# A graph layer on one core: the bias addition placed later on GpSimd, and the order of VectorE's additions

**Profiler page.** How to read it: one execution, slowest core, us unless ns; L and a number is a source line. 1 busy time by engine, 2 the same in 40 slices (tenths; PEclk the granted TensorE clock), 3 DMA queues, 4 the chain that set the end, 5 groups by cost and what they waited for, 6 DMA issues and landing times. The chain is left out here.

```text
span 633.4 us, 14616 instructions
## 1 busy us (share of the span) xinstructions
PE 523.4 (83%) x4089; PEld 463.2 (73%) x4089; DVE 503.9 (80%) x1418; ACT 352.3 (56%) x1103; POOL 435.4 (69%) x447
## 2 busy tenths in 40 slices
PE   1119999997997988998998898979798897988971
PEld 0118999987886978877877786969697786877861
DVE  8814877776775867687888889898999988988986
ACT  5526767764664554665556565656555564555640
POOL 6735787777777777777778777887887858571200
PEclk9999999998999888999999899999989998999985
DMA  6969677664666857877897697977979878877423
GB/s 171 277 159 188 137 172 146 145 128 118 140 152 113 169 117 147 153 147 145 158 159 147 136 179 138 168 136 144 167 153 147 156 129 158 151 152 136 84 35 64
DMA packets 237151, 92.24 MB, mean 146 GB/s; under 512 B 216584, under 2 KB 222858, under 8 KB 236974
## 3 DMA queue, kind: packets, MB, share of 16 engines
q1 hardware_dynamic: 223628, 84.44, 67.3%
q0 software_dynamic: 12544, 6.45, 7.2%
q10 hardware_dynamic: 900, 0.41, 0.3%
HBM read 71.60 MB, written 14.41 MB: 136 GB/s over the span
## 5 line engine op out<-in xcount | busy, mean ns | idle before, releaser
L150 POOL DMA_INDIRECT xg<-in_x_dram,src_idx x368 | 348.2, 946 | 111.5 <-issue 110.6
L878 PE MATMUL bank<-w_bd,spread 128*128 128x128 f32 x1764 | 226.0, 285 | 5.9 <-DVE placed L632 5.4
L878 PEld LDWEIGHTS bank<-w_bd,spread 128*128 128x128 f32 x1764 | 215.6, 200 | 10.1 <-DVE placed L632 9.7
L653 DVE TENSOR_TENSOR agg<-agg,bank 128x99 f32 (+4 forms) x392 | 112.6, 287 | 47.8 <-DVE agg L653 31.0
L620 DVE SCALAR_TENSOR_TENSOR spread<-bank,maps 128x1024 f32<-128x1024 f32 x98 | 119.8, 1222 | 35.6 <-ACT spread L779 23.9
L890 PE MATMUL bank<-placed,onehot 128*128 128x198 f32 (+4 forms) x784 | 127.9, 302 | 20.0 <-DVE agg L653 19.3
L890 PEld LDWEIGHTS bank<-placed,onehot 128*128 128x128 f32 x784 | 108.6, 193 | 25.9 <-issue 11.8
L802 ACT ACTIVATE onehot<-iota_row,minus_plane 128x128 f32<-128x128 f32 x392 | 126.4, 409 | 0.0
L774 ACT ACTIVATE sq<-bank 128x128 f32<-128x128 f32 x98 | 27.2, 277 | 145.2 <-PE bank L860 144.2
L530 POOL TENSOR_TENSOR node<-node,bias 128x512 f32<-128x512 f32 x49 | 62.7, 1279 | 44.1 <-PE bank L900 43.4
L928 PE MATMUL bank<-root_t,nrelu 128*128 128x128 f32 x392 | 58.1, 293 | 24.4 <-DVE node L674 24.4
(11 more groups left out here) (107 smaller groups left out, 551.5 us busy)
## 6 DMA issues: line engine op xcount, KB each, us to landing
maps<-basis_maps SPq DMA_DIRECT2D x392, 128.0 KB
node<-in_x_dram SPq DMA_DIRECT2D x48, 256.0 KB, 5.9
out_dram<-node SPq DMA_DIRECT2D x48, 256.0 KB, 3.5
xg<-in_x_dram,src_idx POOLq DMA_INDIRECT x368
agg<-zeros SPq DMA_DIRECT2D x1, 5120.0 KB, 22.0
basis_maps<-maps_r SPq DMA_DIRECT2D x1, 1024.0 KB
basis_maps<-maps_r SPq DMA_DIRECT2D x1, 512.0 KB
attr_r<-in_edge_attr_dram ACTq DMA_DIRECT2D x1, 384.0 KB
```

What stands on the lines that cost most here:

```text
L150: return nc.gpsimd.indirect_dma_start(out=rows, out_offset=None, in_=x, in_offset=bass.IndirectOffsetOnAxis(idx, 0)).then_inc(landed, 16)
L653: nc.vector.tensor_tensor(a, a, ps_win[t][:, 0:win * CW], ALU.add).then_inc(S["win_added"], 1)
L878: last = nc.tensor.matmul(ps_msg[:, 0:GT * C], spread[g % 2][:, n, :], w_bd[:, k, :], start=(n == 0), stop=(n == K - 1))
```

**Timings so far.**

| what | value |
|---|---|
| median of 3 runs | 637.17 us (636.98 to 637.81) |
| the profiled execution | 635.17 us |
| span of its records | 633.4 us |
| TensorE busy | 523.4 us (83%) |
| VectorE busy | 503.9 us (80%) |
| ScalarE busy | 352.3 us (56%) |
| GpSimd busy | 435.4 us (69%), issue of gathers not counted |
| VectorE busy, 150 to 250 us | 72.09 us |
| VectorE busy, 250 to 350 us | 80.79 us |
| VectorE busy, 350 to 450 us | 90.34 us |
| VectorE busy, 450 to 550 us | 89.96 us |

**Computes.**

```python
h = jnp.maximum(_layernorm(x, axis=-1), 0.0)
messages = jnp.einsum('ek,ei,kio->eo', basis, h[src], weight)
out = zeros.at[dst].add(messages)
degree = zeros.at[dst].add(1)
out = out / jnp.maximum(degree, 1.0)[:, None]
out = out + h @ root_w.T + root_b
return x + out
```

**Modification.** The bias addition waits for the root addition (`summed`) where it waited for the turned nodes, stands behind the gathers of up to ten groups past the front and at the latest of the group before the close, and the root addition no longer waits for it. The last block's mean, which was made into a tile of its own and added later, is made and added in one operation; that operation waits for the bias. The small operations `invert` and `scale_mask` are put between the additions of the windows.

```diff
-BIAS_LAG = 5
+BIAS_LAG = 10
...
-                return [c for c, s in enumerate(fronts) if min(max(s + BIAS_LAG, EARLY), GRP - 1) == g]
+                return [c for c, s in enumerate(fronts) if min(max(s + BIAS_LAG, EARLY), closes[c] - 1, GRP - 1) == g]
...
                         def add_bias(c):
-                            pool.wait_ge(T["xt"], c + 1)
+                            pool.wait_ge(T["summed"], c + 1)
...
                         def add_root(c):
                             dve.wait_ge(T["part"], c + 1)
-                            dve.wait_ge(T["biased"], c + 1)
...
-                            nc.vector.tensor_tensor(
-                                blocks(last_mean[:], CB - DIRECT), sums_of(c)[:, DIRECT:CB, 0:C],
-                                pv_rdeg[:, DIRECT:CB].unsqueeze(2).broadcast_to([P, CB - DIRECT, C]), ALU.mult
-                            ).then_inc(T["last_mean"], 1)
+                            last = slice(DIRECT * C, CC)
+                            dve.wait_ge(T["biased"], c + 1)
+                            nc.vector.scalar_tensor_tensor(
+                                out=node[c % RING][:, last], in0=sums_of(c)[:, DIRECT, 0:C], scalar=pv_rdeg[:, DIRECT:CB],
+                                in1=node[c % RING][:, last], op0=ALU.mult, op1=ALU.add).then_inc(T["last_closed"], 1)
 
                         def add_mean(c):
                             nodes = node[c % RING]
-                            dve.wait_ge(T["summed"], c + 1)
                             dve.wait_ge(T["mean"], c + 1)
                             nc.vector.tensor_tensor(nodes[:, 0:DIRECT * C], nodes[:, 0:DIRECT * C], pv_mean, ALU.add
                                                     ).then_inc(T["closed"], 1)
-                            dve.wait_ge(T["last_mean"], 2 * c + 1)
-                            nc.vector.tensor_tensor(nodes[:, DIRECT * C:CC], nodes[:, DIRECT * C:CC], last_mean[:], ALU.add
-                                                    ).then_inc(T["last_mean"], 1)
...
                             if s in summing:
                                 add_root(summing[s])
-                            if mid:
-                                invert(s - 1)
                             if s in close:
 
                                 dve.wait_ge(T["mean"], close[s] + 1)
-                                dve.wait_ge(T["last_mean"], 2 * close[s] + 1)
+                                dve.wait_ge(T["last_closed"], close[s] + 1)
+
                             if old:
                                 add_window(s - 3, 0, starts[0])
                             if mid:
-                                scale_mask(s - 1)
+                                invert(s - 1)
                             if old:
                                 add_window(s - 3, 1, starts[1])
+                            if mid:
+                                scale_mask(s - 1)
                             if old:
                                 add_window(s - 3, 2, starts[2])
```

More of the change, by code:

```diff
@@ L450, in build_gnn @@
             deg = tmp("deg", [P, CB])
-            last_mean = tmp("last_mean", [P, (CB - DIRECT) * C])
             ps_xc, ps_n, ps_msg, ps_root = bank[0][:, 0:P], bank[1], bank[3], bank[6]
@@ L468, in build_gnn @@
                 "xt", "xt_out", "xc", "sq", "relu", "var", "std", "std_up", "rstd", "root", "biased", "part", "summed",
-                "deg", "rdeg", "mean", "last_mean", "closed")}
+                "deg", "rdeg", "mean", "closed", "last_closed")}
             landed = [sem(f"landed{s}") for s in range(SLOTS)]
@@ L563, in store_nodes @@
                             sp.wait_ge(T["closed"], c + 1)
-                            sp.wait_ge(T["last_mean"], 2 * (c + 1))
+                            sp.wait_ge(T["last_closed"], c + 1)
                             sp.dma_start(blocks_view(out, c), node_view(c)).then_inc(stored[slot], 16)
@@ L688, in invert_degree @@
                             if c:
-                                dve.wait_ge(T["last_mean"], 2 * c)
+                                dve.wait_ge(T["last_closed"], c)
                             nc.vector.reciprocal(pv_rdeg, deg[:]).then_inc(T["rdeg"], 1)
```

**Predicted.** GpSimd was taken to bound the kernel from about 85 to 350 us, then VectorE, about 90% busy. The sum was 637.2 - 8 (GpSimd running less ahead) - 6 (VectorE's 11, less 5 for TensorE) = 623 us, range 613 to 634.

**Effect.** New time over old: 0.964, so faster.

The changed kernel took 614.1 us (median of 4 runs, 612.78 to 618.4) against 637.08 us before (636.81 to 637.81): a ratio of 0.964, 95% interval 0.960 to 0.969. The profiled run of the changed kernel is its slowest, 618.4 us with a span of 616.7 us, so the two traces show 16.7 us of the 23.0 us.

The account below looks back on a forecast made before the run.

Parts of the forecast that it names:

- GpSimd's lead: From about 85 to 350 us: GpSimd need run about 1.5 groups less ahead, at 5.2 us each, saving 8 us once.
- What is freed is its lead: Step claiming the moved bias leaves GpSimd's gather rate unchanged and only shortens how far ahead it must run, 8 us once.
- The rest of the 22.0 us reappears as waits for the gathers: VectorE's 22.0 us of waits for the bias before the root addition: beyond the 8 us saved, they return as gather waits.
- The way to be slower that I had named: Transposition waiting for late gathers stalls TensorE at each step's head, losing about 5.5 us more: 642 us; chance of slower 0.08.
- VectorE's shorter step: Where VectorE sets the step, some 42 of 101 steps: fewer addition waits about 8 us, one-operation last mean about 3 us.
- my discount for TensorE: Of the 11 us gained in steps that VectorE sets, TensorE, nearly as busy, takes back 5.

**Why the prediction was right in its direction and too small.**

The measured 614.1 us lie within the range that I gave (613 to 634 us) but 9 us under the value; I had forecast 14 us of gain, and 23 us came. That the range still held the time, by 1.1 us, is in part luck: no term of my sum and none of my reasons was the head start described below.

**The main cause** of the measured gain, 637.08 to 614.1 us, is that the bias addition no longer stands in GpSimd's queue where it both holds the gathers back and is wanted soon by VectorE. With the bias moved alone, and VectorE's order as before, the kernel took 621.05 us against 636.93 us, 15.9 us less (about 18 us by the ratio 0.971); with VectorE's part alone, the reordered additions and the fused last mean, it took 634.84 us, 2.1 us less.

**GpSimd's lead: right in kind, mis-sized.** I had said that the gathers set the pace from about 85 to 350 us, that their rate would not change, and that the distance between a gather and its use would shrink by about 1.5 groups of edges, 8 us once. The rate did not change (77 and 76 gathers from 150 to 250 us). From the last gather of group 51 (of 98) to its transposition it was 9.4 us before and 4.3 us after, 5.1 us or one group less, and over groups 36 to 60 the mean fell by 5.3 us. So this term was too large.

**GpSimd's head start: the missing term.** "What is freed is its lead" was the step that failed: the same waits also made the gathers late. In the kernel before, GpSimd waited 2.52 and 5.50 us for the first two chunks to be turned before it could add their bias. My sum had no term for these 8 us; I counted GpSimd as without slack only from about 85 us on. But because it has no slack from there on, its late start stays in the queue and is paid after 125 us. In the changed kernel the gathers of group 9 end 10.5 us earlier, and the last gather of group 51 is still 9.6 us earlier. Two runs show that this is a cause. With waits for the first two chunks alone put back into the changed kernel (2.58 and 7.20 us in its trace) it took 625.71 us, some 11.7 us of its gain gone. With the first six bias additions placed two groups later in the kernel before, and all else as it was, it took 629.43 us against 635.54 us, with the distance between gather and use of group 51 unchanged at 9.4 us. The first is about half of the gain, the second a quarter; the parts do not simply add up.

**"The rest of the 22.0 us reappears as waits for the gathers": right.** 11.2 us of them stand before the transposition. The way to be slower that I had named, late gathers that stall TensorE at the head of each step, did not come to weigh: TensorE waited 35.0 us in all for the transposition, against 28.8 us before. That an earlier use alone is not enough was shown by placing the bias three groups past the front instead of five: the wait before the root addition fell from 22.0 us to nothing, but GpSimd was held 16.4 us at the start, 21.1 us of waits for gathers came, and the kernel took 634.44 us against 636.93 us.

**TensorE's clock: not foreseen.** In the kernel before, a wait of 5.55 us for the bias left TensorE idle for 4.64 us, and it came back at the lower clock. TensorE in the timeline of the kernel before, around 205 us:

```profile
203.78 2.12 PE L890 MATMUL bank<-placed,onehot 128*128 128x99 f32 x8 [4.64 <-DVE agg L653]
...
207.19 3.94 PE L878 MATMUL bank<-w_bd,spread 128*128 128x128 f32 x18
```

And the same kernel in stretches (us, busy time of PE, PEld, DVE, ACT and POOL, granted clock, DMA share, GB/s):

```profile
195.00:200.00 5.00, 4.06 (x35) 3.78 (x34) 1.69 (x5) 3.31 (x12) 3.78 (x5) 1.00 1.14 172
200.00:205.00 5.00, 1.22 (x5) 1.05 (x6) 1.85 (x8) 0.00 (x0) 4.22 (x5) 0.90 0.11 20
205.00:210.00 5.00, 4.27 (x19) 4.03 (x20) 4.55 (x16) 1.70 (x7) 3.78 (x5) 0.50 0.48 120
```

From 205 to 210 us the granted clock is 0.50 (1.2 of 2.4 GHz), and the 18 matmuls of one step's messages take 3.94 us, where most steps take 2.17 us at full clock. So a wait of VectorE cost TensorE more than the wait's own length. From 75 to 255 us the mean granted clock rose from 0.94 in the kernel before to 0.99 in the changed one, in these rows in that order:

```profile
75.00:255.00 180.00, 164.12 (x1314) 150.79 (x1313) 130.96 (x395) 107.56 (x360) 140.59 (x146) 0.94 0.69 141
75.00:255.00 180.00, 168.90 (x1414) 155.10 (x1413) 143.63 (x414) 116.33 (x388) 140.99 (x146) 0.99 0.75 150
```

The lead does not need the higher clock. With only the first six additions moved the clock stayed at 0.94 there, and VectorE's spreading for group 36, one operation per step, still started 8.3 us earlier than before. With the bias moved alone the clock was 0.97, and the spreading for group 48 started 16.5 us earlier, against 15.6 us in the changed kernel. How much of the rest is the clock's was not separated by a run.

**VectorE's shorter step: the waits right, the yield near what I said only on top of the moved bias.** I had counted about 20 us of waits between additions to go, 11 us of gain in the late steps and 6 us after a discount for TensorE. 19.6 us of waits went (31.0 to 11.4 us), and the two operations became one (19.0 to 14.8 us, 0.30 us each where I had said 0.2 us). Alone the part gave 2.1 us; on top of the moved bias it gave some 5 to 7 us (0.971 to 0.964 of the time before, 621.05 to 614.1 us). In the traces it comes by losing less, not by gaining late: from group 64 to group 95 the lead over the kernel before fell from 15.8 to 14.0 us in the changed kernel, and from 16.1 to 11.2 us with the bias moved alone. No run shows my discount for TensorE. One reason why the late steps gained nothing is in the rows. A late step of the changed kernel in the timeline:

```profile
575.22 0.67 DVE L672 TENSOR_TENSOR node<-node,bank 128x512 f32<-128x512 f32 x1
...
575.97 1.27 POOL L529 TENSOR_TENSOR node<-node,bias 128x512 f32<-128x512 f32 x1 [5.62 <-DVE node L672]
...
576.65 0.63 DVE L610 TENSOR_TENSOR scaled<-mask,rstd 128x24 f32<-128x24 f32 x1
577.21 0.35 DVE L652 TENSOR_TENSOR agg<-agg,bank 128x198 f32 x1
```

The bias addition now starts when the root addition ends, and the scaling of the mask falls into it: 0.63 us instead of 0.18 us; it ends within 0.05 us of the bias addition (577.24 us). That step takes 6.89 us (571.42 to 578.31); the answering step before takes 6.75 us (585.57 to 592.32). All scalings of the mask took 33.6 us against 23.1 us before, and the 10.5 us stand against what the reordering saved. These are their groups over the span, before and after:

```profile
L611 DVE TENSOR_TENSOR scaled<-mask,rstd 128x12 f32<-128x12 f32 (+4 forms) x98 | 23.1, 236 | 0.1
L610 DVE TENSOR_TENSOR scaled<-mask,rstd 128x12 f32<-128x12 f32 (+4 forms) x98 | 33.6, 343 | 0.3 <-issue 0.3
```

Keeping the two apart in the step of the root addition brought the scalings to 27.9 us and left the time where it was within the intervals (612.71 us), so that this collision costs VectorE time is shown, and that it costs the kernel several us is not.

In these traces only operations whose tensors all lie in SBUF were held up, and not all of those (the fused one takes only its scalar, one column, from PSUM). The Trainium skill, "SBUF — State Buffer", section "SBUF: two separate sides", says that VectorE and GpSimd share a pair of ports as an exclusive lock for a whole instruction, against VectorE operations with two SBUF inputs or in a mode that uses both ports. By that rule an addition that takes one input from PSUM goes on; the trace agrees: window additions of 198 columns took 0.353 us on average while a bias addition ran and 0.356 us otherwise.

What stays open: the profiled run of the changed kernel is 4.3 us above its median, and no trace shows where the faster runs save these. The traces of the other kernels lie up to 5 us from their medians too (629.79 against 634.84 us with VectorE's part alone, 638.5 against 634.44 us with the bias three groups past the front). So the sizes above go by the times where there are times, and the rows show where a gain arises.

**What to carry to other kernels.**

A slow, in-order queue that has no slack later should not be made to wait early, even where nobody waits for it at the time; here 8 us of early waits were worth 6 to 12 us. Follow one unit of its work through both traces, and split its gain into "made earlier" and "used sooner". A side task in such a queue has two prices, the wait for its input and the lead that its consumer forces on the queue, and both go when the task is put where its input is long there and its output not yet wanted. Then look at what the moved task runs beside: on GpSimd it can hold up operations of VectorE whose tensors lie in SBUF.

**What was not expected of the hardware.**

- Beside a bias addition on GpSimd, VectorE's scaling of 24 columns took 0.77 us on average over 13 cases and 0.18 us over 9 others; the maximum of the degrees, 16 columns from SBUF, 1.05 and 0.14 us; the fused operation, with two tensors from SBUF, 0.90 (4 cases) and 0.25 us. The reciprocal of four columns from SBUF (0.168 and 0.166 us) and the transposition (0.297 and 0.290 us) were not held up.
- TensorE idle for 4.64 us came back at half clock, and 18 matmuls took 3.94 us in place of the 2.17 us of most steps.
- Two waits of 8.0 us together in the first 60 us were still worth 6 to 12 us at the end of a kernel of over 600 us.
